# Scores of a head group over three cycles instead of two in a decoder block's cross attention

**Profiler page.** The page is one execution under the profiler, slowest core; times in us unless marked ns, Lnnn a source line. Parts: engine busy times, 40 slices in busy tenths (PEclk is TensorE's granted clock), DMA queues, the critical chain, the costliest instruction groups (busy, mean ns, idle before and its releaser), DMA issues.

```text
span 731.0 us, 12319 instructions
## 1 busy us (share of the span) xinstructions
PE 708.1 (97%) x4074; PEld 553.3 (76%) x4074; DVE 523.3 (72%) x850; ACT 408.5 (56%) x748; POOL 95.3 (13%) x88
## 2 busy tenths in 40 slices
PE   8999999999999999999999999999999989999993
PEld 6788887888888887777667778777766548888883
DVE  5656779668636676766987776676699978677766
ACT  6343233322346666766776776666677774554542
POOL 2000000048000910000000000000004002303703
PEclk9999999999999999999999999999999999999997
DMA  7456552355464756567898775667798624534441
GB/s 279 174 188 246 199 176 84 93 195 173 154 219 154 239 200 202 188 219 243 288 322 297 250 249 196 201 204 228 232 304 305 186 98 135 167 130 130 165 166 60
DMA packets 70681, 145.10 MB, mean 198 GB/s; under 512 B 7920, under 2 KB 8192, under 8 KB 69984
## 3 DMA queue, kind: packets, MB, share of 16 engines
q1 hardware_dynamic: 69200, 137.26, 56.8%
q0 software_dynamic: 1200, 6.70, 2.4%
q10 hardware_dynamic: 224, 0.39, 0.2%
HBM read 142.23 MB, written 2.10 MB: 197 GB/s over the span
## 4 chain that ended last, share of the span: by engine, by line
PE 85%; DMA 5%; DVE 4%; ACT 2%; issue 2%; POOL 1%; SPq 1%; ACTq 0%; DVEq 0%; POOLq 0%
PE bank L562 36%; PE acc L562 15%; PE acc L872 9%; PE bank L774 8%; PE bank L850 7%; PE bank L739 7%; DMA a_raw<-a 2%; DMA wv<-wvh 1%; PE bank L596 1%; PE bank L752 1%; PE bank L801 1%; DMA b_raw<-b 1%; DVE a_lo L1338 1%; ACT a_hi L1044 1%; POOL resid L535 1%
## 5 line engine op out<-in xcount | busy, mean ns | idle before, releaser
L1338 DVE TENSOR_TENSOR a_lo<-a_raw,a_hi 128x1024 fp32r<-128x1024 f32 (+3 forms) x47 | 57.8, 1231 | 79.5 <-ACT a_hi L1044 68.5
L562 PE MATMUL bank<-feat_hi,a_hi 128*128 128x512 f32 x260 | 101.9, 392 | 1.4 <-DVE a_lo L1338 1.2
L562 PE MATMUL bank<-feat_lo,a_hi 128*128 128x512 f32 x260 | 101.2, 389 | 0.0
L562 PE MATMUL acc<-b_hi,tile_hi 128*128 128x512 f32 x224 | 87.4, 390 | 0.8 <-DVE tile_lo L1338 0.8
L562 PE MATMUL acc<-b_hi,tile_lo 128*128 128x512 f32 x224 | 87.2, 389 | 0.0
L872 PE MATMUL acc<-u_sb,prob_t 32*128 32x512 f32 x512 | 73.1, 639 | 1.3 <-ACT u_sb L1237 1.3
L1061 ACT ACTIVATE tile_hi<-pair 128x512 fp32r<-128x512 f32 x53 | 33.3, 628 | 66.3 <-DVE pair L1400 36.4
L774 PEld LDWEIGHTS bank<-t_ring,xn 128*128 128x128 f32 x512 | 62.1, 192 | 8.5 <-issue 7.2
L562 PE MATMUL bank<-feat_hi,a_lo 128*128 128x512 f32 x172 | 67.0, 389 | 0.0
L1204 ACT ACTIVATE t_ring<-bank 128x512 f32<-128x512 f32 x64 | 38.2, 597 | 50.7 <-PE bank L739 50.4
L462 POOL TENSOR_SCALAR scale<-moments 128x4 f32<-128x4 f32 (+1 forms) x9 | 2.6, 284 | 482.9 <-DVEq L1461 482.6
(11 more groups left out here) (161 smaller groups left out, 1677.8 us busy)
## 6 DMA issues: line engine op xcount, KB each, us to landing
wq<-wqn SPq DMA_DIRECT2D x64, 256.0 KB, 3.2
wqi<-ax SPq DMA_DIRECT2D x64, 256.0 KB, 3.7
wv<-wvh SPq DMA_DIRECT2D x64, 256.0 KB, 3.9
wo<-bx SPq DMA_DIRECT2D x64, 256.0 KB, 4.2
a_raw<-w SPq DMA_DIRECT2D x22, 512.0 KB, 3.7
wk<-ax SPq DMA_DIRECT2D x43, 256.0 KB, 4.0
a_raw<-a SPq DMA_DIRECT2D x21, 512.0 KB, 5.0
b_raw<-b SPq DMA_DIRECT2D x34, 256.0 KB, 2.6
```

Of the source, the lines that this page charges most:

```text
L562: mm = pe.matmul(out_ap, w, x, start=start and k == 0, stop=stop and k == len(products) - 1, skip_group_check=True)
L1338: return dve.tensor_tensor(out_ap, whole, high, ALU.subtract)
```

**Old kernel.**

| | before |
|---|---|
| time, median of 3 runs | 731.99 us |
| time of the profiled execution | 732.81 us |
| its span in the trace | 731.0 us |
| TensorE busy (PE) | 708.1 us, 97% |
| VectorE busy (DVE) | 523.3 us, 72% |
| ScalarE busy (ACT) | 408.5 us, 56% |
| share of PE in the chain that ended last | 85% |

**Computes.**

```python
x = _rmsnorm(hidden_states, ln_weight)
h_q = (x @ w_q.T).reshape(b, lq, H, DH)
h_k = (key_value_states @ w_k.T).reshape(b, lk, H, DH)
h_v = (key_value_states @ w_v.T).reshape(b, lk, H, DH)
score = jnp.einsum('bqhd,bkhd->bhqk', h_q, h_k) + position_bias[None]
score = jnp.where(m, score, -jnp.inf)
score = jnp.where(m, jax.nn.softmax(score, axis=-1), 0.0)
attn = jnp.einsum('bhqk,bkhd->bqhd', score, h_v).reshape(b, lq, H * DH)
out = hidden_states + attn @ w_out.T
```

**Modification.**

`group_scores` takes a list of batches instead of a part. The second cycle (j = 1) makes batch 0, the third (j = 2) makes batches 1 and 2, and the fourth (j = 3) makes batch 3, between the weighing and the product of the values with the output weights (for cycles with keys and values of their own, ahead of those). For the very first group the two parts stay as they were.

```diff
-                def group_scores(g, part):
+                def group_scores(g, batches):
                     half = half_of(g * GH)
-                    if part == 0:
+                    if batches[0] == 0:
                         if g > 0:
                             pe.wait_ge(added_ok, g * GH)
                         pe.wait_ge(t_ok, (g + 1) * GH)
                         pe.wait_ge(xn_ok, (half + 1) * C)
                         add_bias(g * GH, g, 0)
-                    for b in range(2 * part, 2 * part + 2):
+                    for b in batches:
                         for c in range(C):
                             mm = pe.matmul(bank[2][:, b * P:(b + 1) * P].rearrange("p (k h) -> p h k", h=GH),
                                            xn[half][:, c, b * SEQ:(b + 1) * SEQ], t_ring[g % 2][:, :, c, b, :], start=False, stop=(c == C - 1),
                                            skip_group_check=True)
-                    if part == 1:
+                    if batches[-1] == HB - 1:
                         mm.then_inc(score_mm, GH)
...
-                        group_scores(0, n + 2)
+                        group_scores(0, ((0, 1), (2, 3))[n + 2])
...
                     if 2 <= n < HN:
                         weigh(n - 2)
+                    if few and j == GH - 1 and 0 <= g and g + 1 < HALVES * GROUPS:
+                        group_scores(g + 1, (3,))
...
                     if few and 1 <= j <= 2 and 0 <= g and g + 1 < HALVES * GROUPS:
-                        group_scores(g + 1, j - 1)
+                        group_scores(g + 1, ((0,), (1, 2))[j - 1])
```

**Forecast.** The matrix engine was taken to set the pace where the change acts. Three fourth cycles at 0.9 us and four at about 0.3 us were summed to some 3.5 us, giving 735.5 us, between 731.8 and 738.5 us.

**After the run.** The kernel now needs 1.2% more time.

The changed kernel takes 741.38 us (median of 4 runs, 740.34 to 742.08), the kernel before 732.44 us on the same chip (731.49 to 733.62). The ratio is 1.012, with a 95% interval from 1.0101 to 1.0138: some 9 us slower. The profiled execution has a span of 738.5 us against 731.0 us.

What follows compares the result with a forecast made beforehand.

Steps and rivals of the forecast that it cites:

- moving work inside TensorE has little to win: In the two stretches without key or value products, moving work within the nearly full matrix engine wins at most some 3 us.
- the mask would come 1.1 us later: In the fourth cycle, scores end at about 547.2 us, the mask began at 546.08 us: mask, exponentials and turn 1.1 us later.
- the price: Seven short fourth cycles: three without keys around them 0.9 us each, four partly hidden about 0.3 us each, some 3.5 us.
- long cycles hide the delay: In the long cycles, with keys and values, the later scores were claimed to stay hidden; no us charged.
- The strongest way to the other side: Vector engine usually late at the mask, fuller fourth cycle fills gaps: 2 us won, 730.0 us; faster by over 0.3%: 0.10.

**Why the prediction was wrong.**

The forecast was slower, and the kernel is slower, but by 9 us (1.2%) where 3.5 us were forecast.

The main cause of the measured outcome: in the seven groups whose fourth cycle makes no values of its own, the scores are complete later. VectorE waits for them in front of the mask (16.6 us of idle time in these seven, none before), and the exponentials, the division and the products behind them come later. In the five of the seven without key products the mask came 6.0 us late in sum, and 5.8 us were lost. With the late batch written where nobody waits for it, and every product in the changed kernel's order, the kernel took 733.95 us against 731.58 us: the loss fell from 1.2% to 0.3%. With no product moved and only the mask held back in these seven cycles, the kernel took 745.84 us against 731.58 us.

In the points below, cycles are counted through the attention, one for each of 64 heads. A loss is the growth, from one group to the next, of the lag with which ScalarE's exponentials of the same head begin behind the kernel before. How late a mask is, is its distance from the end of the third cycle's scores, less the same distance before and less the 0.89 us of the batch that the earlier cycles no longer make.

Point by point:

- That moving work inside TensorE has little to win was right: it was busy 72.69 of 73 us and 63.28 of 66 us in the two stretches before, and no run that kept any of the change came below the kernel before.
- That the mask would come 1.1 us later was nearly right: it came 1.37 us later in the group after cycle 23. About 0.2 us more came because the batch behind the weighing took 1.10 us instead of 0.89 us.
- The step that failed is the price: 0.9 us for each of three fourth cycles, about 0.3 us for each of four others, "where keys or the tail of the stretch hide a part". Both are below the 1.1 us of delay that the forecast had found, no row showed that the rest was hidden, and the terms add up to 3.9 us, not to the 3.5 us of the sum. The seven cost 7.2 us in the trace: 1.20, 1.38, 1.35 and 0.09 us in the first stretch, 0.95, 1.71 and 0.56 us in the second, with 1.56 us at the head of each stretch already taken off, which the next point accounts for. The four without keys ahead of the tail (0.95 to 1.71 us) lost about what their masks were late, 5.2 of 5.5 us in sum. In the cycle at the tail of the second stretch the mask was only 0.5 us late, and 0.56 us were lost. Keys did not make a cycle cheap by themselves. In cycle 27 they stand ahead of the turn and of the batch as well, so that VectorE waited 3.63 us:

```profile
406.87 0.69 DVE L1602 TENSOR_TENSOR score<-bank,mask_add 128x512 f32<-128x512 f32 x1 [3.63 <-PE bank L774]
```

  The mask came 4.65 us behind the third cycle's scores, against 0.94 us before; it was 2.8 us late, the cycles hid half, and 1.35 us were lost. Only cycle 31, the last fourth cycle of the first stretch, followed by long ones, was nearly free: its mask was 2.8 us late as well, and 0.09 us were lost.
- That long cycles hide the delay held inside their stretches. It missed the last fourth cycle of each, behind which short cycles follow. There the change lost 1.56 us twice, 3.1 us together, and no term of the sum stood for it. The weighing of cycle 18, which begins a new accumulation and has to wait until VectorE has emptied the accumulators, took 2.71 us instead of 1.15 us:

```profile
357.53 2.71 PE acc L872 x8
```

  With the change kept in the long groups alone this weighing took 1.82 us (the kernel 732.6 us against 731.58 us): the late mask pushes the emptying back, 0.66 us. With the batch merely moved ahead of the turn it took 2.04 us (the kernel 732.41 us): the batch that left the second cycle had covered the wait for the emptying, 0.89 us. The two add up to the 1.56 us.
- These two terms, 7.2 and 3.1 us, make the 10.4 us that the trace loses in the short cycles. About 1.6 us come back in the long ones, most of which is the one trace of before, since the run that holds back the mask, and changes nothing there, shows 1.2 us. The execution of the changed kernel was also 1.2 us ahead at the start of the attention, which leaves about the 7.5 us between the two spans; the medians differ by 8.9 us.
- The strongest way to the other side, a vector engine that is usually late at the mask so that nobody would wait, is refuted: in the changed kernel it waited 15 times at the mask, 34.1 us, within the attention.

**What to carry to other kernels.**

When work is moved within a full engine, its own time hardly changes; what changes is when its last result exists. Find the consumer of that result, compare its start with the new moment, and if the consumer has no idle time from there to the next product that needs it, charge the delay in full, once for each repetition. Take a part off for other work in the cycle only where a row shows that it hides one: here one cycle with keys hid half of its delay and the other nearly all, while the consumer's idle time, 2.18 us in a long cycle as in a short one, told nothing of the loss. Then look at the borders between stretches, where a part that seemed spare in one cycle may have been covering a wait that occurs only there.

**What the runs showed of the hardware.**

A batch of scores takes 0.89 us of TensorE behind query products, but 1.10 us behind the weighing, whose weights fill only 32 rows. The weight load shows where the time goes: in the changed kernel it waits 0.76 us and begins about when the weighing ends, so the first load is not hidden.

```profile
381.79 1.14 PE L872 MATMUL acc<-u_sb,prob_t 32*128 32x512 f32 x8
...
382.86 0.97 PEld L774 LDWEIGHTS bank<-t_ring,xn 128*128 128x128 f32 x8 [0.76 <-issue]
```

The Trainium skill ("TensorEngine Tiling (Array Packing)", Key Properties) says that a change of the tiling mode drains TensorE; this trace agrees, with the 0.76 us of wait and the 0.2 us of longer work. The kernel before has the same 0.76 us in front of the product of values and output weights, so the wait is moved, not added: that product took 1.06 us then, and 0.86 us in cycle 27 of the changed kernel, where the batch precedes it.
